# Two sums of a recommendation tower later in TensorE's order, one block load ahead of a staging, and last-layer weights padded to 64 columns

### Which function is being tuned?

```python
e = jnp.stack([tbl_f[ids[:, f]] for f in range(32)], axis=1)          # 1024 x 32 x 16
x0 = xk = e
outs = []
for W in (W0, W1, W2):                     # 32x32x64, 32x64x64, 32x64x64
    xk = relu(jnp.einsum('bmd,bhd,mhk->bkd', x0, xk, W))
    outs.append(jnp.sum(xk, axis=2))
z = jnp.concatenate(outs, axis=1)          # 1024 x 192
h = jnp.concatenate([z, dense_ctx], axis=1)
h = jnp.maximum(h @ W_top1 + b_top1, 0.0)  # 208 -> 512
h = jnp.maximum(h @ W_top2 + b_top2, 0.0)  # 512 -> 256
y = h @ W_top3                             # 256 -> 1
```

### Which lines change?

- The sums and squares of unit (1, 0) stand 3.5 slots later, behind step 12 instead of step 6 of layer 1 of unit (0, 0).
- The sums and squares of unit (1, 2) stand 2 slots later, behind four more steps: (0, 1) layer 2 steps 4 and 5, and (1, 1) layer 1 steps 5 and 6. Those of unit (0, 2) stay.
- Block 3 of unit (0, 0) is loaded ahead of the staging of unit (1, 0).
- The weights of the last layer are 64 columns wide, all zero but the first, so its matmul has the shape of the others; the outputs are read from the first partition of whichever half it ran in. For chunk 0 it moves from the run of half 0 to that of half 1, at the same slot, and the runs of both halves are 22 slots long where they were 24 and 20; a chunk's last layer is not planned ahead of the planned end of its layer 2. The weights' load grows from 1 KB to 64 KB.

```diff
 def sum_slot(c, j):
     if j < 0:
-        return (-6, SPLIT_BEGIN + 4)[c]
+        return (-6, SPLIT_BEGIN + 7.5)[c]
     if j == 0:
         return begin(c, 0) + (20, 10)[c]
-    return begin(c, j) + (10 if (c, j) == (0, 1) else 4)
+    return begin(c, j) + ((10, 6)[c] if j == 1 else 4)
...
+            (1, last[1], [(0, layer2[3])] + [(1, i) for i in layer1[1::2]] + [(2, i) for i in layer1[1::2]]
+             + [(1, i) for i in layer2[1::2]] + [(0, end)] + [(2, i) for i in layer2[1::2]]),
             (0, last[1], [(0, layer2[2])] + [(1, i) for i in layer1[0::2]] + [(2, i) for i in layer1[0::2]]
-             + [(1, i) for i in layer2[0::2]] + [(0, end)] + [(2, i) for i in layer2[0::2]] + [(1, end), (2, end)]),
-            (1, last[1], [(0, layer2[3])] + [(1, i) for i in layer1[1::2]] + [(2, i) for i in layer1[1::2]]
-             + [(1, i) for i in layer2[1::2]] + [(2, i) for i in layer2[1::2]])]
-    plan = []
+             + [(1, i) for i in layer2[0::2]] + [(2, i) for i in layer2[0::2]] + [(1, end), (2, end)])]
+    plan, until = [], {}
...
+            if i == end:
+                at = max([at] + [until[n, before] for before in layer2 if (n, before) in until])
             plan.append((at, one, half, n, i))
             at += steps * one
+            until[n, i] = at
...
-        wt3 = mlp(H2 // P)
+        wt3 = mlp(H2 // P * HK).rearrange("p (c k) -> p c k", k=HK)
...
             load_block(0, 0, 2)
+            load_block(0, 0, 3)
             stage(1, 0)
             sp.wait_ge(x0_staged[1], 32)
             load_first_step(1, 0)
-            load_block(0, 0, 3)
             load_block(1, 0, 0)
...
-                    nc.scalar.copy(y_sb[:, first:first + rows], bank[0:1, 0:rows]).then_inc(hidden_made, 1)
+                    nc.scalar.copy(y_sb[:, first:first + rows], bank[half * HK:half * HK + 1, 0:rows]).then_inc(hidden_made, 1)
...
-                    w, x, bank = wt3[:, k:k + 1], h2[:, k, cols], bank[0:1, :]
+                    w, x = wt3[:, k, :], h2[:, k, cols]
...
-    arrays["W_top3"] = np.asarray(inputs["W_top3"]).reshape(-1, P).T
+    arrays["W_top3"] = np.zeros((P, H2 // P, HK), np.float32)
+    arrays["W_top3"][:, :, 0] = np.asarray(inputs["W_top3"]).reshape(-1, P).T
```

More of the change, by code:

```diff
@@ L184, in mlp_plan @@
             one = MLP_CHUNKS[n][1] / COLS
+            if i == end:
+                at = max([at] + [until[n, before] for before in layer2 if (n, before) in until])
             plan.append((at, one, half, n, i))
             at += steps * one
+            until[n, i] = at
     return sorted(plan)
 def mlp_done_order():
-    ends = [(at + one * (MLP_STEPS[MLP_PARTS[i][0]] - 1), at, n, i, half) for at, one, half, n, i in mlp_plan()]
-    return [(end + 1.2, n, i, half) for end, at, n, i, half in sorted(ends)]
+    ends = [(at + one * (MLP_STEPS[MLP_PARTS[i][0]] - 1), n, i, half) for at, one, half, n, i in mlp_plan()]
+    return [(end + 1.2, n, i, half) for end, n, i, half in sorted(ends, key=lambda part: part[0])]
 def in_order(works):
```

### What does the profiler show before the change?

The page is one execution under the profiler, slowest core; times in us unless marked ns, Lnnn a source line. Parts: engine busy times, 40 slices in busy tenths (PEclk is TensorE's granted clock), DMA queues, the critical chain, the costliest instruction groups (busy, mean ns, idle before and its releaser), DMA issues.

```text
span 618.5 us, 8379 instructions
## 1 busy us (share of the span) xinstructions
PE 593.0 (96%) x2878; PEld 210.9 (34%) x2878; DVE 522.5 (84%) x456; ACT 315.4 (51%) x539; POOL 458.0 (74%) x351
## 2 busy tenths in 40 slices
PE   3779999999999999999999999999999999999998
PEld 2532323333333333333333333333333333333344
DVE  0258788999999999999999999999999999988500
ACT  1333565545555635665455465553565545543554
POOL 6778777788787888888887888888887886565300
PEclk9899999999999999999999999999999999999999
DMA  5667778788878777786777877677767776750000
GB/s 149 229 243 254 301 287 302 269 283 301 284 273 285 275 262 257 240 291 222 274 256 282 280 277 272 228 283 285 270 195 277 289 282 235 272 198 2 0 1 1
DMA packets 46495, 146.36 MB, mean 237 GB/s; under 512 B 9891, under 2 KB 24613, under 8 KB 34166
## 3 DMA queue, kind: packets, MB, share of 16 engines
q1 hardware_dynamic: 38262, 143.72, 63.8%
q0 software_dynamic: 8192, 2.11, 3.0%
HBM read 141.08 MB, written 4.72 MB: 236 GB/s over the span
## 4 chain that ended last, share of the span: by engine, by line
PE 83%; DMA 8%; POOL 4%; issue 2%; DVE 1%; SPq 1%; ACT 1%; DVEq 0%
PE acc L760 74%; DMA x_rows<-gathered 4%; PE x_ps L755 4%; POOL gathered L562 4%; DMA x_wide<-x_rows 3%; PE x_ps L834 2%; PE sums_ps L834 2%; DVE dve_ring L691 1%; SPq L470 1%; DMA gathered<-in_table,idx 1%; DMA base_sb<-in_base 0%; SPq L452 0%; DVE pair_squares L703 0%; ACT x_wide L660 0%; ACT x_ps L631 0%
## 5 line engine op out<-in xcount | busy, mean ns | idle before, releaser
L691 DVE TENSOR_TENSOR dve_ring<-x_wide,x_ps 128x1024 f32<-128x1024 f32 x423 | 483.4, 1215 | 49.8 <-issue 32.6
L760 PE MATMUL acc<-dve_ring,w_sb 128*64 128x512 f32 (+1 forms) x1724 | 499.9, 589 | 7.2 <-DVE dve_ring L691 7.0
L562 POOL DMA_INDIRECT gathered<-in_table,idx x256 | 245.1, 957 | 67.1 <-issue 60.1
L760 PEld LDWEIGHTS acc<-dve_ring,w_sb 128*64 128x64 f32 x1724 | 161.4, 138 | 280.3 <-issue 255.9
L574 POOL TENSOR_TENSOR pool_ring<-x_wide,x_sb 128x1024 f32<-128x1024 f32 x89 | 211.8, 2382 | 60.2 <-PE acc L760 40.0
L760 PE MATMUL acc<-pool_ring,w_sb 128*64 128x512 f32 x356 | 161.8, 592 | 0.0
L631 ACT ACTIVATE x_ps<-acc 64x512 f32<-64x512 f32 (+1 forms) x132 | 73.5, 557 | 136.2 <-PE acc L760 133.8
L760 PE MATMUL acc<-pair_squares,w_sb 128*64 128x512 f32 (+1 forms) x216 | 92.1, 577 | 1.2 <-ACT pair_squares L611 1.2
L641 ACT COPY x_sb<-layer_out 64x512 f32<-64x512 f32 x128 | 79.0, 617 | 3.6
L760 PEld LDWEIGHTS acc<-pool_ring,w_sb 128*64 128x64 f32 x356 | 47.8, 137 | 62.5 <-issue 60.8
L611 ACT ACTIVATE pair_squares<-x_ps 128x1024 f32<-128x1024 f32 x26 | 26.7, 1026 | 71.7 <-PE sums_ps L755 71.6
(11 more groups left out here) (43 smaller groups left out, 164.8 us busy)
## 6 DMA issues: line engine op xcount, KB each, us to landing
x_wide<-x_rows SPq DMA_DIRECT2D x96, 1024.0 KB, 7.9
x_wide<-x_rows SPq DMA_DIRECT2D x32, 768.0 KB, 5.8
x_wide<-x_rows SPq DMA_DIRECT2D x32, 256.0 KB
gathered<-in_table,idx POOLq DMA_INDIRECT x256
x_rows<-gathered SPq DMA_DIRECT2D x32, 128.0 KB
pair_squares<-x_rows SPq DMA_DIRECT2D x6, 256.0 KB, 5.4
w_sb<-in_w SPq DMA_DIRECT2D x2, 512.0 KB, 4.7
x_rows<-gathered SPq DMA_DIRECT2D x32, 16.0 KB
```

The source lines that it names most:

```text
L562: pool.indirect_dma_start(gathered[:, c, j % 2, e * DIM:(e + 1) * DIM], None, table, bass.IndirectOffsetOnAxis(ap=idx[:, unit, e:e + 1], a ...
L691: nc.vector.tensor_tensor(dve_ring[:, c, slot:slot + width, :], x0_step(c, j, layer, i, width).rearrange("p (s n) -> p s n", n=COLS), x_ps ...
L760: done = nc.tensor.matmul(part, w, x[:, cols], start=first, stop=last)
```

### How long did it take before?

| what | value |
|---|---|
| median of 3 runs | 618.9 us (618.14 to 619.58) |
| the profiled execution | 620.34 us |
| its span, first to last instruction | 618.5 us |
| busy: TensorE, VectorE, GpSimd, ScalarE | 593.0, 522.5, 458.0, 315.4 us |
| mean granted clock of TensorE | 0.994 of 2.4 GHz |

### What was predicted before the run?

The prediction saw room only at the start, a queue of DMAs as much as an order of matmuls, and in the last 10 us. 3.0 + 2.6 = 5.6 us off gave a median of 613.3, range 611.8 to 616.0.

### What happened to the run time?

Run time went down by 0.67%.

| what | value |
|---|---|
| median after, 15 runs | 615.91 us (613.57 to 618.44) |
| median before, 15 runs | 619.97 us (618.14 to 621.90) |
| ratio | 0.9933, 95% interval 0.9919 to 0.9947 |
| the profiled execution after, its span | 617.07, 615.3 us |

The kernel became 4.1 us faster, by the interval 3.3 to 5.0. Forecast were 5.6, 3.0 of them at the start and 2.6 at the end. The end gives its 2.6 in every profiled execution. That leaves about 1.5 us for the start in the median (0.6 to 2.4 by the interval), and the start scatters by several microseconds from one execution to the next.

A forecast was written before the change was run, and what follows sets the result against it.

The forecast's parts named there:

- The end: Last layer: wide weights let its matmuls run beside the other half's small K-steps; gain 2.6 us, low end 0.2.
- the gain of the queue, D = 1.7 us: SyncE's DMA queue: with block 3 loaded earlier, staging (0, 1) lands 1.7 us earlier, and later landings keep that gain.
- The late staging: Rival: staging (1, 0) lands 3.4 us late behind block 3, lead 0.5, time 615.8; chance 0.07.
- 1.3 + D: Sums of (0, 3): 1.3 us to spare before plus the queue's gain D limit the start's gain to 3.0 us.
- The cap of 1.9 on D: Upper bound on the queue's gain: staging (0, 1) is issued near 38.9 and needs 3.21 us to land.
- The lead: TensorE's gain at the start: 3.4 us after the sums of (1, 2), cut to 3.0 at (0, 3), kept to the end.
- P: TensorE's gain before layer 2 of (0, 0), from the later sums of (1, 0), limited by ScalarE's squares: 1.6 us.
- The later sums of (1, 2): Four more steps ahead of these sums fill their wait for a load; 0.3 us of it is left.
- The clock's fall: Rival: a new 2.2 us idle time before layer 2 of (0, 0) drops TensorE's clock; 614.1, chance 0.08.
- 0.5 after 32 us: Sign that the prediction is wrong: the clock shows 0.5 after 32 us.
- The rival without overlap: Rival: the halves don't overlap in the last layer, so the end gives 0.2 us; time 615.7, chance 0.07.

The follow-up runs named there:

- experiment 1: The kernel before with only the end's part: the last layer's wide weights and new plan; 617.22 us, ratio 0.9941.
- experiment 4: The kernel before with only the sums and squares of (1, 2) moved behind four more steps; 620.45 us, ratio 0.9988.
- experiment 7: The kernel before with only the last layer's weights 64 wide, old halves and order; 83.63 us from the last sums to the end.
- experiment 2: The kernel before with only the start's part: both sums' moves and block 3 ahead of the staging; 618.78 us, ratio 0.9960.
- experiment 3: The kernel before with only block 3 of (0, 0) moved ahead of the staging of (1, 0); 619.76 us, ratio 0.9982.
- experiment 5: The changed kernel with 19 thrown-away matmuls before and inside TensorE's new idle time, to keep the clock up; 616.32 us, ratio 0.9938 to the kernel before.
- experiment 8: The changed kernel with the last layer's weights one column wide again, new halves and order kept; 86.66 us from the last sums to the end.
- 10: The changed kernel with the sums of (0, 3) two steps later in TensorE's order; 615.43 us, ratio 0.9922 to the kernel before.
- experiment 9: The changed kernel with block 3 issued behind staging (1, 0) but ahead of the wait for its landing; 616.40 us, ratio 0.9948 to the kernel before.
- 11: The changed kernel with block 3 issued just behind staging (1, 0) and the sums of (0, 3) two steps later; 616.31 us, ratio 0.9944 to the kernel before.
- experiment 12: The changed kernel, block 3 issued just behind staging (1, 0), sums of (0, 3) two steps later, sums of (1, 0) behind step 11; 616.08 us, 0.9924 to before.
- Experiment 6: The changed kernel with block 3 of (0, 0) issued on ScalarE's DMA queue instead of SyncE's; 615.40 us, ratio 0.9914 to the kernel before.

### Why the prediction came out as it did

**The step that failed is the gain of the queue, D = 1.7 us.** The median of 615.91 lies inside the stated range, 0.1 us from its upper end, and outside the forecast's own 612.3 to 614.4. That the range takes it in is luck in part: its upper part was there for rivals, and none of them accounts for the median. The late staging (615.8) is nearest in number, but the staging was 1.5 us late, not 3.4.

Where the stagings landed, read as above from the first load issued behind each (in the last row, from the first-step load):

| block 3 of (0, 0) | executions | (1, 0) | (0, 1) | between | (0, 3) |
|---|---|---|---|---|---|
| behind staging (1, 0)'s landing: before, 1, 4, 7 | 4 | 31.91 to 32.46, mean 32.2 | 44.06 to 46.12, 44.8 | 12.5 | 105.12 to 107.89, 106.2 |
| ahead of it: after, 2, 3, 5, 8, 10 | 6 | 33.28 to 35.04, mean 33.7 | 43.52 to 46.05, 44.6 | 10.9 | 103.42 to 107.70, 105.7 |
| behind its issue: 9, 11, 12 | 3 | 32.34 to 33.10, mean 32.6 | 42.15 to 43.06, 42.7 | 10.1 | 104.00 to 104.67, 104.2 |

(Experiment 6, with block 3 on the other queue: 33.91, 44.23 and 108.14.)

D was 0.2 at staging (0, 1) (44.8 - 44.6) and 0.5 at (0, 3). The executions scatter by 2 to 4 us, so each of these two differences has a standard error of some 0.6 and 0.9 us. The times say the same more firmly: they leave 1.5 us for the start, where 1.3 + D was forecast, so D is near 0.2 (-0.7 to 1.1 by the interval).

Two terms of D were mis-sized. The staging lands 1.5 us later, not 0.9. And taking 1 MB out from between shortens the stretch by 1.6 (12.5 - 10.9), not 2.63; I had priced it at the rate of a full queue. But the loads of (1, 0)'s blocks 0 and 1 do not run at it when they follow a first-step load alone; before, after and experiment 9:

```profile
34.90:42.40 7.50, 6.36 (x47) 3.09 (x48) 2.35 (x2) 3.14 (x5) 5.67 (x7) 1.00 1.01 385
```

```profile
36.30:42.00 5.70, 4.44 (x26) 1.56 (x24) 0.57 (x1) 3.80 (x7) 4.19 (x5) 1.00 0.93 316
```

```profile
33.90:38.90 5.00, 3.27 (x30) 1.79 (x30) 2.79 (x3) 0.00 (x0) 3.78 (x5) 1.00 1.01 382
```

5.70 us at 316 GB/s are 1.8 MB, which take 4.7 at 385: 1.0 us lost, about what is missing between 1.6 and 2.63. The five other profiles of the second row show 294 to 327 GB/s in the same stretch and experiment 6 shows 322; those of experiments 1, 4, 7 and 11, with block 3 behind, show 373 to 391. Why it is slower when block 3 has gone ahead is not settled. In the trace the large packets of these stretches (6 and 8 KB) mostly take 0.3 us; 2 to 10 of them take over a microsecond in each of the seven slow stretches and none in those of before and experiments 1, 4, 7, 9 and 11; experiment 12, with three, stands between at some 360 GB/s. No run told their cause.

The cap of 1.9 on D was also wrong in its reason. It took the issue of staging (0, 1) to stay near 38.9; it moved to 36.25, but the staging landed no earlier for it. And D does not stay: counted from the profile of before, it is -1.5 at staging (0, 1) and -0.7 at (0, 3) after, -0.6 and 1.0 in experiment 3.

With D = 0.2 the sum is 1.3 + 0.2 + 2.6 = 4.1, and with 0.5 it is 4.4; 4.1 was measured. With means this loose, meeting it to a tenth is luck.

**What held.** The lead is cut at the sums of (0, 3) to the slack there plus D. From staging (0, 3)'s landing to the sums of (1, 3) it was 22.63 us before (105.74 to 128.37) and 21.37 after (106.44 to 127.81): 1.26 us of slack, forecast 1.3. In experiments 2, 5, 6 and 8, which have the changed start, it was 21.48, 21.54, 21.40 and 21.37, although the landing lies anywhere from 103.42 to 108.14: the landing of this staging sets the time, and its scatter is the scatter of the start. The slack of before is not as firm: with the same start, experiment 7 shows 22.59 but experiment 1 only 22.03, which leaves 0.7.

In the profiled execution D was -0.7 (105.74 - 106.44), so the start gained 0.56 there (128.37 to 127.81), and that is why its span shrank by only 3.2. In the profiled execution of experiment 5, with the clock at 2.4 GHz there, the staging landed at 103.42, so D was 2.3; its sums of (1, 2) start at 92.44 and its span is 612.4, where 92.4 and 612.9 were forecast. So the chain of steps was right, and D is the term that an execution may or may not bring.

P, TensorE's own gain before layer 2, was 1.6 by forecast. The layer starts at 43.54, 1.1 earlier (44.64 before), although the first step came 0.7 later in this execution: 1.8 from there. That the sums set it by way of ScalarE is shown by 6.7 us from sums to layer 2 in the changed kernel and in experiments 2, 5, 6, 9, 10 and 11, with the sums anywhere from 36.19 to 38.53.

The later sums of (1, 2) start without a wait in this execution, and with 0.2 to 1.0 us in experiments 2, 6, 8 and 10, where 0.3 was forecast; alone (experiment 4) their gain can't be measured. The forecast overlooked the sums of (0, 2), which stayed: they wait 0.22 us at 79.24 in this execution, 1.27 in experiment 2 and 0.94 in 6, where nothing waited before.

The clock's fall, a rival, did happen in this execution, and by the prediction's own words (0.5 after 32 us) it was a sign of being wrong. Experiment 5 shows that it isn't what the median misses. The rival judged by the length of the idle time (2.19 left the clock up, 2.98 was followed by a fall); other profiles don't bear a length out. The 2.98 us before the first step of after are followed by 1.00, as are 3.48 before the sums of (1, 0) in experiment 3, while 1.97 in experiment 12 are followed by 0.51.

**The end** was forecast at 2.6 and gives 2.7 (85.94 - 83.28). The rival without overlap is out. The Trainium skill ("TensorE: Matmul & The Clock Gate", "The mechanism") has the rule that a weight load overlaps a running matmul only with other row groups. By that rule 1.9 would have been left; here all loads use all rows, and the records of the last layer still come every 0.43 us beside those of the other half, as in the middle of the kernel, so the trace disagrees with it. What the forecast of the end didn't part, width and order, experiments 7 and 8 do: the width is nearly all of it.

### What carries over to other kernels?

Taking bytes out of the way of a short, waited-for transfer does not gain bytes divided by the full rate: what stays has its own latency, and moved less densely here. Date the same landing in several executions before you build on one; here it scattered by 4.3 us, more than twice the term that was forecast. And when a narrow operand stops two halves of an engine from overlapping, first make it wide: the order alone gained nothing here.

### What did the runs show of the hardware?

A matmul with one weight column (two records) held up the next weight load of the other half of TensorE's columns by 0.86 us with 512 columns moving and by 0.65 with 384 (before and experiment 8); with 64 weight columns, 63 of them zero, it did not (after and experiment 7). Why, no run told. A load of 1 MB issued ahead of a 144 KB staging delayed its landing by 1.5 us in the mean, and the same load issued just behind it by 0.4. In the profiled execution 3.42 us at half clock at 44 us cost nothing at the sums of (0, 3), 60 us later, where TensorE still waited 0.64 us for a load. Idle times of 1.97 us and of 2.98 us have each been followed by half clock (experiment 12 and before), and idle times of 2.98 us and 3.48 us by full clock (after and experiment 3).
